# Splitting the last scatters unevenly over two tables, and a last norm in groups

### What does this kernel compute?

```python
def _layernorm(x, axis=-1, eps=1e-05):
    m = jnp.mean(x, axis=axis, keepdims=True)
    v = jnp.var(x, axis=axis, keepdims=True)
    return (x - m) / jnp.sqrt(v + eps)
...
g = jnp.einsum('th,eih->eti', x, Wg)
u = jnp.einsum('th,eih->eti', x, Wu)
z = jax.nn.silu(g) * u
zw = z * cw.T[:, :, None]
out = jnp.einsum('eti,ehi->th', zw, Wd)
out = out + jax.nn.silu(x @ Sg.T) * (x @ Su.T) @ Sd.T
...
x = _layernorm(x + ffn(x))
```

### What was edited?

Tiles 0 to 69 are scattered as before, alternately to the even and the odd table. Tiles 70 to 78 all go to the odd one, and each waits for the scatter just ahead of it. The even table is loaded straight into `acc` as soon as tiles 66 and 68 have landed, the odd one after all scatters, in eight groups of 1, 1, 2, 4, 4, 2, 1 and 1 tiles. The norm's small operations are done once per group; ScalarE takes all the squares, and VectorE scales and shifts 13 of the 16 tiles (all but 2, 6 and 10) with a tensor_scalar. The sum is written onto `acc`.

```diff
@@ -40,6 +40,7 @@
 NTILES = 79
 assert NTILES >= (PICKS + NE * (ST - 1)) // ST
 COLS = NTILES + 4
+EARLY = 70
 RING = 4
 EW = KD * 2 * FI + IB * D
 ROW = 2 * D + 2 * TOPK
@@ -1971,10 +1972,11 @@
                             y = stored(pool, t)
                             if t == 1:
                                 pool.wait_ge(m.s_yb, 16 * NQ)
-                            if t >= 2:
-                                pool.wait_ge(s_yo[(t - 2) % U], ((t - 2) // U + 1) * 16)
+                            before = t - 2 if t < EARLY else t - 1
+                            if before >= 0:
+                                pool.wait_ge(s_yo[before % U], (before // U + 1) * 16)
                             pool.wait_ge(tl.sem, tl.value("y", st))
-                            pool.indirect_dma_start((ya, yb)[t % 2][:, :], bass.IndirectOffsetOnAxis(m.to[:, t:t + 1], 0), y[:, :], None,
+                            pool.indirect_dma_start((ya, yb)[t % 2 if t < EARLY else 1][:, :], bass.IndirectOffsetOnAxis(m.to[:, t:t + 1], 0), y[:, :], None,
                                                     compute_op=ALU.add).then_inc(s_yo[t % U], 16)
                     for j in range(U):
                         pool.wait_ge(s_yo[j], 16 * len(range(j, NTILES, U)))
@@ -2103,88 +2105,84 @@

         def combine_and_normalise(m):

-            even = m.ring[:, :].bitcast(F32)[:, 0:NT * D].rearrange("p (t d) -> p t d", t=NT)
             odd = xhl[:, :, :, :].rearrange("p a k t -> p (a k t)").bitcast(F32).rearrange("p (t d) -> p t d", t=NT)
-            s_even, s_odd, s_out = [sem(f"co_even{t}") for t in range(NT)], [sem(f"co_odd{q}") for q in range(NQ)], sem("co_out")
-            N0, LATE = Step(None, 0), 2
-
-            def on_act(t):
-                return t % 2
-            DV = Timeline(sem("co_dve"), [], 0, [x for t in range(NT + LATE) for x in ([f"sum{t}"] + ([f"ng{t}"] if on_act(t) else [f"st{t}", f"ag{t}"]) if t < NT else [])
-                             + ([f"iv{t - LATE}", f"sh{t - LATE}"] if t >= LATE else [])])
-            AC = Timeline(sem("co_act"), [], 0, [x for t in range(NT + LATE) for x in ([f"vs{t}"] * on_act(t) + [f"sq{t}"] if t < NT else [])
-                                                 + ([f"no{t - LATE}"] if t >= LATE else [])])
+            GROUPS = [(0, 1), (1, 1), (2, 2), (4, 4), (8, 4), (12, 2), (14, 1), (15, 1)]
+            NGR = len(GROUPS)
+            s_even, s_odd, s_out = sem("co_even"), [sem(f"co_odd{g}") for g in range(NGR)], sem("co_out")
+            N0 = Step(None, 0)
+
+            def tiles(g):
+                return range(GROUPS[g][0], GROUPS[g][0] + GROUPS[g][1])
+
+            def on_dve(t):
+                return t % 4 != 2 or t == NT - 2
+
+            def normed(g, there):
+                return [f"no{t}" for t in tiles(g) if on_dve(t) == there]
+            DV = Timeline(sem("co_dve"), [], 0, [x for g in range(NGR + 1) for x in (
+                ([f"sum{t}" for t in tiles(g)] + [f"ng{g}"] if g < NGR else []) + ([f"iv{g - 1}", f"sh{g - 1}"] + normed(g - 1, True) if g else []))])
+            AC = Timeline(sem("co_act"), [], 0, [x for g in range(NGR + 1) for x in (
+                ([f"vs{t}" for t in tiles(g)] + [f"sq{g}"] if g < NGR else []) + (normed(g - 1, False) if g else []))])

             def wait(eng, tl, name):
                 eng.wait_ge(tl.sem, tl.value(name, N0))

+            def rows_of(g):
+                return slice(GROUPS[g][0], GROUPS[g][0] + GROUPS[g][1])
+
             def sync(sp, s_yo):
-                for j in (1, 3):
+                sp.wait_ge(m.s_yb, 16 * NQ)
+                for j in (0, 2):
+                    sp.wait_ge(s_yo[j], 16 * len(range(j, EARLY, 4)))
+                for q in range(NQ):
+                    sp.dma_start(acc[:, q * TQ:(q + 1) * TQ, :], ya[q * QT:(q + 1) * QT, :].rearrange("(t p) d -> p t d", p=P)).then_inc(s_even, 16)
+                for j in range(4):
                     sp.wait_ge(s_yo[j], 16 * len(range(j, NTILES, 4)))
-                def load_odd(q):
-                    sp.dma_start(odd[:, q * TQ:(q + 1) * TQ, :], yb[q * QT:(q + 1) * QT, :].rearrange("(t p) d -> p t d", p=P)
-                                 ).then_inc(s_odd[q], 16)
-
-                def load_even(q):
-                    for t in range(q * TQ, (q + 1) * TQ):
-                        sp.dma_start(even[:, t, :], ya[t * P:(t + 1) * P, :]).then_inc(s_even[t], 16)
-                load_odd(0)
-                for j in (0, 2):
-                    sp.wait_ge(s_yo[j], 16 * len(range(j, NTILES, 4)))
-                load_even(0)
-                for q in range(1, NQ):
-                    load_odd(q)
-                    load_even(q)
+                for g in range(NGR):
+                    t, n = GROUPS[g]
+                    sp.dma_start(odd[:, t:t + n, :], yb[t * P:(t + n) * P, :].rearrange("(t p) d -> p t d", p=P)).then_inc(s_odd[g], 16)
                 for t in range(NT):
-                    wait(sp, AC, f"no{t}")
+                    wait(sp, DV if on_dve(t) else AC, f"no{t}")
                     sp.dma_start(out[t * P:(t + 1) * P, :], acc[:, t, :]).then_inc(s_out, 16)
                 sp.wait_ge(s_out, 16 * NT)

             def scalar(act):
...
+                for g in range(NGR + 1):
+                    if g < NGR:
+                        wait(act, DV, f"ng{g}")
+                        for t in tiles(g):
+                            AC.mark(act.activation(odd[:, t, :], acc[:, t, :], ACT.Square, bias=var[:, t, 0:1], accum_out=mv[:, t, 1:2]),
                                     f"vs{t}", N0)
-                            wait(act, AC, f"vs{t}")
-                            i = act.activation(rstd[:, t, :], mv[:, t, 1:2], ACT.Sqrt, bias=eps[:, :], scale=1 / D)
-                        else:
-                            wait(act, DV, f"ag{t}")
-                            i = act.activation(rstd[:, t, :], mv[:, t, 1:2], ACT.Sqrt, bias=eps[:, :])
-                        AC.mark(i, f"sq{t}", N0)
-                    if t >= LATE:
-                        n = t - LATE
-                        wait(act, DV, f"sh{n}")
-                        AC.mark(act.activation(acc[:, n, :], acc[:, n, :], ACT.Identity, bias=shift[:, n, 0:1], scale=rstd[:, n, 0:1]),
-                                f"no{n}", N0)
+                        wait(act, AC, f"vs{tiles(g)[-1]}")
+                        AC.mark(act.activation(rstd[:, rows_of(g), :], mv[:, rows_of(g), 1:2], ACT.Sqrt, bias=eps[:, :], scale=1 / D), f"sq{g}", N0)
+                    if g:
+                        for t in tiles(g - 1):
+                            if not on_dve(t):
+                                wait(act, DV, f"sh{g - 1}")
+                                AC.mark(act.activation(acc[:, t, :], acc[:, t, :], ACT.Identity, bias=shift[:, t, 0:1], scale=rstd[:, t, 0:1]),
+                                        f"no{t}", N0)

             def vector(dve):
-                for t in range(NT + LATE):
-                    if t < NT:
-                        dve.wait_ge(s_odd[t // TQ], 16)
-                        dve.wait_ge(s_even[t], 16)
-                        if on_act(t):
-                            DV.mark(dve.scalar_tensor_tensor(acc[:, t, :], odd[:, t, :], 1.0, even[:, t, :], ALU.mult, ALU.add,
+                dve.wait_ge(s_even, 16 * NQ)
+                for g in range(NGR + 1):
+                    if g < NGR:
+                        dve.wait_ge(s_odd[g], 16)
+                        for t in tiles(g):
+                            DV.mark(dve.scalar_tensor_tensor(acc[:, t, :], odd[:, t, :], 1.0, acc[:, t, :], ALU.mult, ALU.add,
                                                              accum_out=mv[:, t, 0:1]), f"sum{t}", N0)
-                            wait(dve, DV, f"sum{t}")
-                            DV.mark(dve.tensor_scalar(var[:, t, :], mv[:, t, 0:1], -1 / D, None, ALU.mult), f"ng{t}", N0)
-                        else:
-                            DV.mark(dve.tensor_tensor(acc[:, t, :], odd[:, t, :], even[:, t, :], ALU.add), f"sum{t}", N0)
-                            wait(dve, DV, f"sum{t}")
-                            DV.mark(dve.bn_stats(ln_st[:, t, :], acc[:, t, :]), f"st{t}", N0)
-                            wait(dve, DV, f"st{t}")
-                            DV.mark(dve.bn_aggr(mv[:, t, :], ln_st[:, t, :]), f"ag{t}", N0)
-                    if t >= LATE:
-                        n = t - LATE
-                        wait(dve, AC, f"sq{n}")
-                        DV.mark(dve.reciprocal(rstd[:, n, :], rstd[:, n, :]), f"iv{n}", N0)
-                        wait(dve, DV, f"iv{n}")
-                        if on_act(n):
-                            i = dve.tensor_tensor(shift[:, n, :], var[:, n, :], rstd[:, n, :], ALU.mult)
-                        else:
-                            i = dve.scalar_tensor_tensor(shift[:, n, :], mv[:, n, 0:1], -1.0, rstd[:, n, :], ALU.mult, ALU.mult)
-                        DV.mark(i, f"sh{n}", N0)
```

(56 more changed lines are left out.)

### What does the profiler show before the change?

The page is one execution under the profiler, slowest core; times in us unless marked ns, Lnnn a source line. Parts: engine busy times, 40 slices in busy tenths (PEclk is TensorE's granted clock), DMA queues, the critical chain, the costliest instruction groups (busy, mean ns, idle before and its releaser), DMA issues. The chain is left out here.

```text
span 1799.8 us, 38774 instructions
## 1 busy us (share of the span) xinstructions
PE 1704.9 (95%) x15285; PEld 983.5 (55%) x15285; DVE 1318.8 (73%) x2251; ACT 919.3 (51%) x1545; POOL 899.9 (50%) x731
## 2 busy tenths in 40 slices
PE   6999999899999999999999999999799999899990
PEld 4676766465555555555555555555454555455550
DVE  5778789678888888888888888888879444444445
ACT  5566656665646564555455555555731333333335
POOL 7643034555645555546455555465531555555550
PEclk9999999999999999999999999999989999999995
DMA  9720020211412213214122131122144678887669
GB/s 253 173 49 20 8 62 3 92 68 53 131 61 98 85 63 98 85 58 131 64 79 87 43 104 62 56 87 70 66 165 138 152 153 217 204 225 153 118 101 298
DMA packets 84945, 190.40 MB, mean 106 GB/s; under 512 B 10848, under 2 KB 29664, under 8 KB 82720
## 3 DMA queue, kind: packets, MB, share of 16 engines
q1 hardware_dynamic: 61104, 129.44, 21.3%
q0 software_dynamic: 23088, 58.37, 16.0%
q10 hardware_dynamic: 576, 0.11, 0.0%
HBM read 124.68 MB, written 63.21 MB: 104 GB/s over the span
## 5 line engine op out<-in xcount | busy, mean ns | idle before, releaser
L288 PE MATMUL bank<-xhl,front_h 128*128 128x512 f16 x704 | 269.4, 383 | 11.6 <-DVE front_l L409 10.5
L289 PE MATMUL bank<-xhl,front_h 128*128 128x512 f16 x704 | 269.0, 382 | 0.0
L290 PE MATMUL bank<-xhl,front_l 128*128 128x512 f16 x704 | 268.8, 382 | 0.0
L1047 POOL TENSOR_TENSOR xa_xs<-xa_xs,sn 128x512 f32<-128x512 f32 x160 | 232.0, 1450 | 45.8 <-ACT xa_xs L1099 45.8
L1058 POOL TENSOR_TENSOR xa_sc<-xa_sc,xa_rs 128x1024 f32<-128x1024 f32 x32 | 60.8, 1901 | 374.1 <-DVE xa_rs L1312 374.1
L1052 POOL TENSOR_TENSOR xa_rr<-xa_x,xa_xs 128x512 f32<-128x512 f32 x160 | 233.1, 1457 | 12.7 <-DVE xa_x L1207 0.2
L288 PE MATMUL bank<-out_h,xa_oh 128*128 128x512 f16 x512 | 194.1, 379 | 10.7 <-DVE xa_ol L1189 7.0
L1977 POOL DMA_INDIRECT scratch_y<-raw_front,moe_to x79 | 125.3, 1586 | 144.9 <-DVE mo_zl L2030 119.7
L290 PE MATMUL bank<-out_h,xa_ol 128*128 128x512 f16 x512 | 194.0, 379 | 0.0
L289 PE MATMUL bank<-out_l,xa_oh 128*128 128x512 f16 x512 | 194.0, 379 | 0.0
L1098 ACT ACTIVATE xa_xs<-bank 64x512 f32<-64x512 f32 x160 | 94.9, 593 | 131.0 <-PE bank L290 126.7
(11 more groups left out here) (304 smaller groups left out, 4670.1 us busy)
## 6 DMA issues: line engine op xcount, KB each, us to landing
xa_rawc<-in_ew SPq DMA_DIRECT2D x32, 768.0 KB, 5.6
moe_ring<-scratch_w SPq DMA_DIRECT2D x16, 1536.0 KB
scratch_w<-xa_chunk_h SPq DMA_DIRECT2D x32, 384.0 KB, 2.3
scratch_w<-xa_chunk_l SPq DMA_DIRECT2D x32, 384.0 KB, 3.3
raw_front<-in_xwq SPq DMA_DIRECT2D x8, 1024.0 KB, 7.9
raw_out<-in_xwo SPq DMA_DIRECT2D x8, 1024.0 KB, 5.3
scratch_y<-xa_zero SPq DMA_DIRECT2D x18, 256.0 KB, 5.8
acc<-in_x POOLq DMA_DIRECT2D x4, 1024.0 KB, 10.0
```

The lines of the kernel that those rows point to most:

```text
L288: pe.matmul(out_ap, ah, bh, start=start and m == 0, stop=False)
L289: pe.matmul(out_ap, ah, bl, start=False, stop=False)
L290: mm = pe.matmul(out_ap, al, bh, start=False, stop=stop and m == n - 1)
L1047: PO.mark(pool.tensor_tensor(xr, xr, sn[:, :].rearrange("p (a s) -> p a s", a=1) .to_broadcast([P, QT // S, S]), ALU.mult), f"sm{r}", st)
```

### How long did it take before?

| what | value |
|---|---|
| measured time | 1801.9 us |
| profiled execution, its span | 1799.8 us |
| PE busy in the whole span | 1704.9 us (95%) |
| PE busy from 1760 to 1800 us | 0 |
| issues of the last eleven scatters, by GpSimd | 1717.1, 1721.7, 1726.2, 1730.8, 1735.3, 1740.8, 1744.4, 1749.0, 1753.0, 1757.2, 1760.0 us |
| first sum of the two tables, on VectorE | 1770.0 us |
| sum of a tile, 128x512 (VectorE) | 0.69 us |
| sum, and the three small operations of 128x1 with it, an odd tile | 1.07 us |
| square of a tile, and reading its accumulator (ScalarE) | 0.72 + 0.19 us |
| scaling of a tile (ScalarE) | 0.81 us |
| a scaling by one number per row on VectorE, 128x512 out of PSUM (elsewhere in the kernel) | 0.75 us |
| scaling of the last tile | ends at 1796.2 us |
| packets of the run; under 8 KB | 84945; 82720 |

### What was expected?

The end was taken as bound by the chain of scatters into the two tables, then by the DMA engines. Terms: -5 us behind the last scatter, +3.5 us slip, +5 us under the even load: +3.5 us, 1804 us, range 1795 to 1812.

### What happened to the run time?

The kernel now needs 0.87% more time.

The changed kernel takes 1818.5 us against 1802.4 us for the kernel before on the same chip: the ratio is 1.0087, 95% interval 1.0072 to 1.0102. That is 16 us slower, beyond the forecast range of 1795 to 1812 us. The profiled execution after has a span of 1816.5 us, against 1799.8 us.

The account below looks back on a forecast made before the run.

Parts of the forecast that it names:

- the last nine scatters would be in series: End of the kernel: from tile 70 on every scatter waits for the one ahead; the delay is never made up.
- the part behind the last landing shrinks to 28 to 33 us: Behind the last scatter: 35.2 us before, 28 to 33 us after, removing 2 to 7 us, say 5.
- the DMA engines as the limit of the end before: Last 35 us before the change: DMA share 1.05 at 393 GB/s; taking out 4.2 MB of loads frees some 10.7 us.
- VectorE set the pace in the new order: Behind the last scatter: VectorE's sums, scalings and small operations take 19 to 24 us, so not all 10.7 us come back.
- First step that failed: Scatters from tile 70 on: 4.65 us from issue to landing per step, last one at 1763.2, slip 3.5 us in all.
- Second step that failed: Even table's load beside four or five scatters in series: 1 to 2 us more a scatter, 5 us in all.
- The argument that packets of 2 KB would disturb less than the weights' 12 KB: Even table's load: a scatter took 9.7 us under a weight load; smaller packets should add only 1 to 2 us.
- The rival that the prediction named: Even load hardly stretches scatters, scaling runs at 0.35 us: 3.5 us against 7 us, about 1798 us; chance of faster 0.28.

### Why was the prediction wrong?

**Main cause.** From tile 70 on each of nine scatters waits until the one just ahead has landed, and such a chain goes slower than the tiles come. It was 58.0 us from the scatter of tile 69 to that of tile 78, against 38.3 us before, and everything else at the end waits for it: the last tile's result was ready 13.6 us before its scatter started. Putting only those waits into the kernel before, with both tables and the late loads left alone, made it 0.44 to 0.91% slower over all runs (medians 1813.2 against 1803.0 us). Taking them out of the changed kernel, by a third table for the even tiles from 70 on, brought it from 0.72 to 1.02% above the kernel before to 0.14 to 0.33% below (medians 1797.1 against 1800.3 us), with the early load still there. The third table was neither loaded nor summed, so this shows what the waits cost and not what a complete kernel would take.

**What was right.** The prediction saw that the last nine scatters would be in series, that their delay is never made up, and that the part behind the last landing shrinks to 28 to 33 us: it was 29.0 us, 6.2 less than before, where 5 was forecast. Of that, 2.3 us are that the first sum starts 3.0 us behind the landing and not 5.3, and 3.8 us that the 29.8 us from the first sum to the end became 26.0. Two of its reasons hold only in part. It named the DMA engines as the limit of the end before. They were full there (share 1.05), but so was ScalarE (9.90 of 10 us from 1780 to 1790), and from 1777.6 to the last scaling the chain that ended last runs through ScalarE alone:

```profile
1780.75 0.76 ACT acc L2159
1781.51 0.82 ACT moe_ring L2148 x2
```

So the 3.8 us may come from the smaller load or from the scalings that ScalarE no longer does; no run separates the two. It also had VectorE set the pace in the new order. VectorE was busy for 20.0 of the 29.0 us, at the lower end of the 19 to 24 given, and between 1799.96 and 1807.06 the chain runs through ScalarE, mostly its squares. The scaling on VectorE took 0.49 to 0.55 us, inside the 0.35 to 0.75 that were given. The Trainium skill, page "VectorE: DVE Perf Modes", section "The perf-mode tier table", gives a tensor_scalar in fp32 out of SBUF the doubled rate and a tensor_tensor not; the trace agrees in kind, though not by a factor of two: a scaling by itself took 0.55 us, and a tensor_tensor of the same size, the sum of an even tile in the kernel before, 0.69 us.

**First step that failed: 4.65 us for a step of the chain, 3.5 us of slip in all.** The 4.65 us are the time from a scatter's start to its landing. Behind a landing GpSimd needs another 0.7 us before the next scatter starts. In the changed kernel without the even table's load, the last four steps were 5.2 to 5.3 us; of those with a gather issued between the scatters, two were 6.4 and 6.7 us. So tiles 69 to 78 took 50.2 us there: 11.9 us of slip, not 3.5. Nine times 0.7 us are 6.3 of the missing 8.4 us, and the rest is about what those two steps were longer. The 0.7 us stood in the trace of before: ScalarE's last result was ready at 1759.24, and the scatter that it released started at 1759.99. The error of each step counted nine times, since all nine lie on the path. The row of a scatter is no help, as it shows 1.55 us; the Trainium skill, page "Perfetto Trace Analysis", section "DMA Instruction — SWDGE (GPSIMD)", says that the profiler's end for such a DMA is when the descriptors have been made, not when the data have moved. The trace agrees: in the kernel before, the changed one and five of the six tried, the last scatter landed 4.5 to 4.8 us after its start, in the one with the waits alone, beside a load of 1 MB, 6.2 us after it, and the row showed 1.55 us each time.

**Second step that failed: 1 to 2 us more for each of four or five scatters under the even table's load, 5 us in all.** With and without the load, tiles 69 to 78 took 58.0 and 50.2 us, so it cost 7.8 us. It ran from 1725.0 to about 1742, beside two scatters only, whose steps were 9.8 and 8.4 us against 5.3 and 6.7 without it: 4.5 and 1.8 us more. The other 1.5 us are spread over the seven steps behind the load; what made them longer is open. The argument that packets of 2 KB would disturb less than the weights' 12 KB was wrong for the first of them: 9.8 us is what a weight load did to a scatter before (9.7 us). And this cost is there only because of the waits in series. With waits two ahead the same load held one scatter up as long, 10.2 us to the start of the one that waited for it, but cost the end only 0.5 us.

**The sum.** Forecast: 3.5 + 5 - 5 = +3.5 us. The two profiles: 11.9 + 7.8 - 6.2 = +13.5 us, and the measured difference is 16 us. The profile of the changed kernel stood 3.0 us behind when tile 69 came, 2.9 us of it already at 690 us, where both kernels are the same. Runs of the kernel before differ among themselves by 4.05 us on that chip, so this may be chance. In the six kernels tried, too, the measured ratio lies 0.7 to 2.3 us above what the profile's part from tile 69 on explains, no more than about what each interval reaches to either side; what makes these microseconds is open.

**The rival that the prediction named**, that the load hardly stretches the scatters and the time is 1798 us, did not come true: with the waits in series the load cost 7.8 us. It cost little, 0.5 us, only with those waits gone, in the kernel of 1797.1 us.

### What carries over to other kernels?

A chain of DMAs where each waits for the landing of the last costs, per step, the time to land plus what the issuing engine needs from the landing to the next start; both must be read from the trace, and compared with the pace at which work arrives. Here a wait two ahead gave 9 us for a landing of 4.65 us and took up a load beside it for 0.5 us, and a wait one ahead left nothing. What bringing a load forward is worth depends on the order that it replaces: 11.3 us against the same norm with the whole even table loaded first behind the last landing (29.0 against 40.3 us), but 6.2 us against the kernel before, which loads the two tables in turn (35.2 us), and part of that may be the norm's. Either is lost if scatters on the path must be put in series for it.

### What was not expected of the hardware?

- GpSimd started a scatter 0.7 us after what released it, whether that was an engine's result (1759.24 to 1759.99) or a landing (a step of 5.26 us, of which the landing took 4.59). SyncE issued its first load about 0.1 us after the last landing (1787.52 to 1787.65).
- Two single scatters beside a 4 MB load took 9.8 and 8.4 us a step, against 5.3 and 6.7 us without it, with the DMA share at 1.05.
- The chain of scatters holds back the gathers too, as GpSimd issues both in order: TensorE stood idle for 3.75 us at 1739.6 for rows of a later tile, and its granted clock, 0.83 on average from 1740 to 1750, was 0.50 from 1744 to 1746, its lower level of 1.2 GHz. In the run with the third table TensorE's longest wait of that kind was 0.3 us. It cost nothing here, as the scatters were later still: each tile's result was ready before the scatter ahead of it had landed.
- In the new order ScalarE loads its table for the square root (1.28 us, at 1792.3) behind the first square, where VectorE waits for the root. Before, it was loaded at 1759.2, while the last scatter was still on its way. What that costs wasn't tried.
